# Input products of a recurrence made ahead of it and parked in HBM, and routing work spread over steps

**Profiler page.** How to read it: one execution, slowest core, us unless ns; L and a number is a source line. 1 busy time by engine, 2 the same in 40 slices (tenths; PEclk the granted TensorE clock), 3 DMA queues, 4 the chain that set the end, 5 groups by cost and what they waited for, 6 DMA issues and landing times.

```text
span 442.2 us, 14647 instructions
## 1 busy us (share of the span) xinstructions
PE 366.5 (83%) x5523; PEld 321.8 (73%) x5523; DVE 321.5 (73%) x1283; ACT 216.3 (49%) x628; POOL 148.0 (33%) x238
## 2 busy tenths in 40 slices
PE   3766765777767798999998799999987998999991
PEld 2545554556655687999987689988976988999991
DVE  6588777897887488777689887688788644654483
ACT  2243435745766455666653456654645442444430
POOL 5010010012663002720573066274003736700561
PEclk9999999995955699999999999999999998999996
DMA  5572480091104012552443233334313525644221
GB/s 157 187 208 87 135 202 2 15 285 36 38 34 110 2 26 64 113 94 67 90 80 80 55 103 98 75 83 102 84 44 62 150 66 105 145 102 73 62 73 54
DMA packets 79901, 40.36 MB, mean 91 GB/s; under 512 B 36915, under 2 KB 76503, under 8 KB 79834
## 3 DMA queue, kind: packets, MB, share of 16 engines
q1 hardware_dynamic: 75706, 31.04, 29.5%
q0 software_dynamic: 3840, 7.87, 6.4%
q10 hardware_dynamic: 288, 0.52, 0.4%
HBM read 11.37 MB, written 19.66 MB: 70 GB/s over the span
## 4 chain that ended last, share of the span: by engine, by line
PE 47%; DVE 29%; ACT 9%; issue 8%; DMA 3%; POOL 3%; POOLq 0%; DVEq 0%; ACTq 0%
PE gate_ps L1001 7%; PE z_ps L1097 5%; PE z_ps L1100 5%; PE z_ps L1104 5%; PE z_ps L1101 5%; PE eo_ps L1135 5%; PE eo_ps L1131 4%; PE eo_ps L1132 4%; DVE h_lo L880 4%; ACT tanh_c L604 4%; DVE uv L919 4%; DVE gates L922 3%; PE gate_ps L961 3%; DVE h_a L927 3%; ACT gates L595 3%
## 5 line engine op out<-in xcount | busy, mean ns | idle before, releaser
L880 DVE SCALAR_TENSOR_TENSOR h_lo<-z_ps,h_hi 128x512 f16<-128x512 f32 x136 | 93.2, 686 | 37.1 <-ACT h_hi L583 36.1
L583 ACT ACTIVATE h_hi<-z_ps 128x512 f16<-128x512 f32 x136 | 80.4, 591 | 62.4 <-PE z_ps L1104 60.8
L1100 PE MATMUL z_ps<-x_parts,w 128*128 128x128 f16 x544 | 101.5, 223 | 0.0
L1104 PE MATMUL z_ps<-x_parts,w 128*128 128x128 f16 x544 | 101.1, 223 | 0.0
L1101 PE MATMUL z_ps<-x_parts,w 128*128 128x128 f16 x544 | 101.1, 223 | 0.0
L1131 PE MATMUL eo_ps<-w,h_hi 128*128 (+1 forms) x544 | 100.9, 222 | 0.0
L1135 PE MATMUL eo_ps<-w,h_lo 128*128 (+1 forms) x544 | 100.7, 222 | 0.2 <-issue 0.2
L1132 PE MATMUL eo_ps<-w,h_hi 128*128 (+1 forms) x544 | 100.6, 221 | 0.0
L1001 PEld LDWEIGHTS gate_ps<-h_a,wh_parts 128*128 128x128 f16 x1016 | 40.7, 100 | 61.7 <-DVE h_a L927 59.8
L1001 PE MATMUL gate_ps<-h_a,wh_parts 128*128 128x32 f16 x1016 | 47.4, 182 | 44.7 <-DVE h_a L927 44.4
L546 POOL DMA_INDIRECT x_sorted<-x_row,place x60 | 59.5, 991 | 56.1 <-DVE place L863 40.0
(11 more groups left out here) (185 smaller groups left out, 696.2 us busy)
## 6 DMA issues: line engine op xcount, KB each, us to landing
eo_sorted<-taken SPq DMA_DIRECT2D x19, 256.0 KB
x_sorted<-zeros SPq DMA_DIRECT2D x3, 1472.0 KB, 8.2
x_all<-in_x_dram SPq DMA_DIRECT2D x32, 64.0 KB
w_raw<-in_L_ffn_ew_dram SPq DMA_DIRECT2D x2, 1024.0 KB, 7.8
x_rows<-x_row SPq DMA_DIRECT2D x8, 256.0 KB, 2.7
out_dram<-x_all SPq DMA_DIRECT2D x32, 64.0 KB
x_sorted<-zeros SPq DMA_DIRECT2D x1, 1216.0 KB, 12.2
hs<-in_L_ffn_ew_dram SPq DMA_DIRECT2D x4, 256.0 KB, 4.1
```

The lines of the kernel that those rows point to most:

```text
L583: nc.scalar.activation(h_hi[u % H_SLOTS][:, :], z_ps[u % Z_SLOTS][:, :], ACT.Relu).then_inc(s_relu, 1)
L880: nc.vector.scalar_tensor_tensor(h_lo[u % H_SLOTS][:, :], z_ps[u % Z_SLOTS][:, :], 0.0, h_hi[u % H_SLOTS][:, :], ALU.max, ALU.subtract).th ...
L1100: nc.tensor.matmul(out_k, w1[0][k][:, e, :], parts[:, 0, cols], start=False, stop=False, skip_group_check=True)
L1104: last = nc.tensor.matmul(out_k, w1[1][k][:, e, :], parts[:, 0, cols], start=False, stop=(k == KT - 1), skip_group_check=True)
```

**Timings so far.**

- median of 3 runs: 443.63 us
- the profiled execution's own time: 444.35 us
- its span in the trace: 442.2 us
- PE busy: 366.5 us (83%)
- DVE busy: 321.5 us (73%)
- ACT busy: 216.3 us (49%)
- POOL busy: 148.0 us (33%)
- mean granted clock of TensorE: 0.942
- moved by DMA: 40.36 MB

**Task.**

```python
xW = jnp.einsum('ntd,dk->tnk', x, Wx) + b
def step(carry, xw_t):
    prev_h, prev_c = carry
    a = xw_t + prev_h @ Wh
    i = jax.nn.sigmoid(a[:, :Hdim])
    f = jax.nn.sigmoid(a[:, Hdim:2 * Hdim])
    o = jax.nn.sigmoid(a[:, 2 * Hdim:3 * Hdim])
    g = jnp.tanh(a[:, 3 * Hdim:])
    next_c = f * prev_c + i * g
    next_h = o * jnp.tanh(next_c)
    return ((next_h, next_c), next_h)
...
normed = hidden_states * jax.lax.rsqrt(var + 1e-08) * norm_weight
shared = jnp.maximum(normed @ sw1 + sb1, 0.0) @ sw2 + sb2
...
probs = jax.nn.sigmoid(flat @ router_w.T)
scores, idx = jax.lax.top_k(probs, TOPK)
w = scores / (jnp.sum(scores, axis=-1, keepdims=True) + 1e-06)
...
h = jnp.maximum(jnp.einsum('td,edh->teh', flat, ew1) + eb1[None, :, :], 0.0)
eo = jnp.einsum('teh,eho->teo', h, ew2) + eb2[None, :, :]
routed = jnp.einsum('teo,te->to', eo, comb)
return shared + routed.reshape(b, s, -1)
```

**Modification.** The x product of groups 2 to 25 is made whole in steps 2 to 25, that of groups 26 to 31 in steps 47 to 52, in the PSUM banks of the experts' second layer: a transpose in the group's step, bias and four matmuls in the next, a ScalarE copy out in the one after. Groups 2 and 3 stay in SBUF; the others are stored to HBM, 256 KB each, fetched back over two more buffers, and copied by ScalarE into the gate bank two steps before the group starts. The loads of the second-layer weights, of expert biases and of later x stand between these stores in steps 4 to 21 instead of before the first step. In routing, the pairs of a chunk are compared by halves of it, the rest is split over more steps, and the shares are computed after the places.

```diff
@@ -113,22 +125,24 @@
 
 
...
+        self.rank, self.count, self.sort, self.place = {}, {}, {}, {}
         self.scatter = {}
         quads = [Quad(max(GS * QU * (q + 1) + 4, SPLIT_AT + 4), None, QU * q, QU) for q in range(G // QU)]
         for c in range(NC):
             end = GS * (first_group(c) + CHUNKS[c])
-            late = end >= T
-            self.compare[c] = end + 2
-            self.count[c] = end + (5 if late else 6)
-            at = self.count[c]
+            quick = c == 0
+            self.rank[c] = end + (3 if quick else 4)
+            self.count[c] = end + 5
+            self.sort[c] = end + (5 if quick else 6)
+            self.place[c] = end + (6 if quick else 8)
+            at = self.place[c]
             for i in range(CHUNKS[c]):
                 at += 2 if (at + 1) % GS == 0 and at + 1 < T else 1
                 self.scatter[first_group(c) + i] = at
...
-        self.compare[NC] = T + 2
+        self.rank[NC] = T + 4
         quads.sort(key=lambda q: (q.dense, q.ready, q.chunk is not None, q.chunk or 0, q.first))
         self.quads = quads
@@ -194,15 +212,46 @@
     return s // GS - 1 if s % GS == 0 and 0 < s <= T else None
 
 
-def turns_x(s):
-    g = s // GS + 2
-    return g if s % GS == 3 and g < G else None
-def primes(s):
+FIRST_EARLY, FIRST_PAUSE = 2, 26
+PAUSE = 47
+STAGES, RING = 2, 2
+def early_step(g):
+    return g if g < FIRST_PAUSE else PAUSE + g - FIRST_PAUSE
+def early_turn(s):
+    found = [g for g in range(FIRST_EARLY, G) if early_step(g) == s]
+    return found[0] if found else None
+def early_product(s):
+    return early_turn(s - 1)
+def early_take(s):
+    return early_turn(s - 2)
+def kept(g):
+    return g < FIRST_EARLY + RING
+def fills_bank(s):
 
     g = s // GS + 1
-    return (g, s % GS) if g < G else None
+    return g if s % GS == 2 and FIRST_EARLY <= g < G else None
+def fetch_step(g):
+    return max(GS * (g - 1 - RING) + 3, early_step(g) + 4)
+assert not any(PAUSE - 1 <= s <= PAUSE + G - FIRST_PAUSE for s in PLAN.unit_at)
 
 
 class Uses:
...
+            load_x(4)
...
-            for e in (SHARED, *range(E)):
-                sp.dma_start(w2_raw(slice(e, e + 1))[:, 0, :, :],
-                             (sw2 if e == SHARED else ew2[e]).rearrange("(k p) o -> p k o", p=128)).then_inc(s_w2_in, 16)
-            load_x(4)
-            sp.wait_ge(s_consts, 2)
-            load_x(5)
-            load_x(6)
+            def later_loads(s):
+                if 4 <= s < 8:
+                    if s == 4:
+                        load_w2(SHARED)
+                    load_w2(2 * (s - 4))
+                    load_w2(2 * (s - 4) + 1)
+                if 8 <= s < 12:
+                    load_group(16 + 2 * (s - 8), 5)
+                    load_group(17 + 2 * (s - 8), 5)
+                if 12 <= s < 18:
+                    (load_b2 if s % 2 else load_b1)((s - 12) // 2)
+                if 18 <= s < 22:
+                    load_group(24 + 2 * (s - 18), 6)
+                    load_group(25 + 2 * (s - 18), 6)
 
             for s in range(PLAN.end):
+                g = early_take(s)
+                if g is not None and not kept(g):
+                    sp.wait_ge(s_early_taken, g - FIRST_EARLY + 1)
+                    sp.dma_start(x_part[g], stage[g % STAGES][:, :]).then_inc(s_stage[g % STAGES], 16)
+                for g in range(FIRST_EARLY + RING, G):
+                    if fetch_step(g) == s:
+                        sp.wait_ge(s_stage[g % STAGES], 16 * staged_before(g % STAGES, max(i + 1 for i in range(FIRST_EARLY, G) if early_step(i) + 2 <= s)))
+                        sp.wait_ge(s_bank, g - RING - FIRST_EARLY + 1)
+                        sp.dma_start(ring[g % RING][:, :], x_part[g]).then_inc(s_ring[g % RING], 16)
+                later_loads(s)
@@ -607,6 +699,23 @@
                     act.wait_ge(s_rms, g + 1)
                     act.wait_ge(s_raw, g + 1)
                     nc.scalar.mul(x_row[:, g, 0, :], misc_ps[:, 0:D], rms[:, g:g + 1]).then_inc(s_hi, 1)
+                g = early_take(s)
+                if g is not None:
+                    act.wait_ge(s_early, g - FIRST_EARLY + 1)
+                    if kept(g):
+                        into = ring[g % RING]
+                    else:
+                        into = stage[g % STAGES]
+                        if g == FIRST_EARLY + RING:
+                            act.wait_ge(s_wx, 1)
+                            act.wait_ge(s_wh, 1)
+                        wait(act, s_stage[g % STAGES], 16 * staged_before(g % STAGES, g))
+                    nc.scalar.copy(into[:, :], eo_ps[g % 2][:, :]).then_inc(s_early_taken, 1)
+                g = early_turn(s)
+                if g is not None:
+                    act.wait_ge(s_early_turned, g - FIRST_EARLY + 1)
+                    wait(act, s_early, g - FIRST_EARLY - 1)
+                    nc.scalar.copy(x_t[g % 2][:, :], z_ps[0][:, 0:128]).then_inc(s_early_x, 1)
                 if s in PLAN.unit_at:
                     relu(*PLAN.unit_at[s])
                 if s in PLAN.out_at and PLAN.out_at[s].routed:
@@ -614,10 +723,14 @@
                 g = turns_rows(s - 1)
                 if g is not None:
                     nc.scalar.activation(probs[:, g, :], raw_logits[:, g, :], ACT.Sigmoid, scale=rms[:, g:g + 1]).then_inc(s_probs, 1)
-                g = turns_x(s)
+                g = fills_bank(s)
                 if g is not None:
-                    act.wait_ge(s_misc, MISC.of("x", g) + 1)
-                    nc.scalar.copy(x_t[g % 2][:, :], misc_ps[:, 0:128]).then_inc(s_misc_read, 1)
+                    if kept(g):
+                        act.wait_ge(s_early_taken, g - FIRST_EARLY + 1)
+                    else:
+                        act.wait_ge(s_ring[g % RING], 16 * fetched_before(g % RING, g + 1))
+                    act.wait_ge(s_gates_act, GS * (g - 1))
+                    nc.scalar.copy(gate_ps[g % 2][:, :], ring[g % RING][:, :]).then_inc(s_bank, 1)
                 for j in part_step(s, 0):
                     part = PARTS[j]
@@ -787,92 +900,111 @@
                     dve.wait_ge(s_part[j], 4)
                     nc.vector.scalar_tensor_tensor(b_raw[:, part, :], part_mid[j % 2][:, 0:n, :], below[:, 1:2], b_raw[:, part, :], ALU.mult, ALU.add).then_inc(s_part[j], 1)
 
+            def compare(c, h, at):
+                g0, n = halves(c)[h]
+                i0 = g0 - first_group(c)
+                p = probs[:, g0:g0 + n, :]
+                own, other = p.unsqueeze(3).broadcast_to([128, n, E, E]), p.unsqueeze(2).broadcast_to([128, n, E, E])
+                more, same = above[:, i0:i0 + n, :, :], equal[:, i0:i0 + n, :, :]
+                done = c * PAIRS + h * PAIRS // 2
+                if at == 0:
+                    dve.wait_ge(s_probs, g0 + n)
+                    dve.wait_ge(s_consts, 3)
+                    nc.vector.tensor_tensor(more, other, own, ALU.is_gt).then_inc(s_pairs, 1)
+                    nc.vector.tensor_tensor(same, other, own, ALU.is_equal).then_inc(s_pairs, 1)
+                if at == 1:
+                    dve.wait_ge(s_pairs, done + 2)
+                    nc.vector.tensor_tensor(same, same, before[:, :, :].unsqueeze(1).broadcast_to([128, n, E, E]), ALU.mult).then_inc(s_pairs, 1)
+                    dve.wait_ge(s_pairs, done + 3)
+                    nc.vector.tensor_tensor(more, more, same, ALU.add).then_inc(s_pairs, 1)
+            def rank_half(c, h):
+                g0, n = halves(c)[h]
+                i0 = g0 - first_group(c)
+                dve.wait_ge(s_pairs, c * PAIRS + (h + 1) * PAIRS // 2)
...
             def route(c, s):
 
...
-                    then(nc.vector.tensor_tensor(above[:, 0:ng, :, :], other, own, ALU.is_gt))
...
+                if s == PLAN.rank[c]:
+                    rank_half(c, 1)
+                    dve.wait_ge(s_route, r0 + 2)
+                    if c < NC:
+                        nc.vector.memset(mask[:, ng, :], 0.0)
...
-                    dve.wait_ge(s_route, c * ROUTE + 15)
+                if c < NC and s == PLAN.sort[c] + 1:
...
-                    dve.wait_ge(s_misc_read, use + 1)
+                if c < NC and s == PLAN.place[c]:
+                    dve.wait_ge(s_misc_read, MISC.of("counts", c) + 1)
                     then(nc.vector.tensor_tensor(picked[:, :, 0:ng, :], chosen[:, :, 0:ng, :],
...
-                if s == PLAN.count[c] + 1:
+                if c < NC and s == PLAN.place[c] + 1:
...
+                if s == (PLAN.rank[c] + 2 if c == NC else PLAN.place[c] + 2):
+                    r1 = r0 + (6 if c == NC else 15)
+                    dve.wait_ge(s_route, r1)
+                    then(nc.vector.scalar_tensor_tensor(total[:, 0:ng], scores[:, 0, 0:ng], EPS_TOP, scores[:, 1, 0:ng], ALU.add, ALU.add))
...
-                nc.tensor.matmul(gate_ps[g % 2][:, :], bias[:, ROW_B, :], picks[:, :, :].rearrange("p k c -> p (k c)"),
+            def start_bank(bank):
```

(155 more changed lines are left out.)

37 lines of the change are left out of this document (8 added, 29 removed).

**After the run.** Change in run time: +5.4%.

The changed kernel takes 466.05 us (median of 4 runs, 465.44 to 468.04) beside 442.12 us for the kernel before on the same chip: a ratio of 1.0543, 95% interval 1.0472 to 1.0613. It is 5.4% slower.

What follows compares the result with a forecast made beforehand. The prediction took the matmul engine to bound the recurrence step once units run. Its terms summed as 443.6 - 17 + 10 = 436.6 us; it forecast 436.5 us, with 425 to 448 us to hold 8 times in 10.

Steps and rivals of the forecast that it cites:

- Waits for a stage, 1 us: In the recurrence, 256 KB stores a step meet loads on DMA engines already busy 0.58; waits cost 1 us.
- The way named as the strongest to end slower: Stores queue behind weight loads, ScalarE waits 1 us in each of 24 recurrence steps, clock falls for longer: 452 us.
- Comparisons split over steps, 3 us gained: In routing, chunk comparisons, five operations of about 0.69 us, are split over steps; three chunks inside the recurrence gain 3 us.
- A quarter product each step is worth 14 us once the experts' layers (units) run: Steps 2 to 124 lose about 0.37 us of matmul-engine work each; of 25 us possible, 14 us remain as gain.
- Whole products cost 5 us in steps 2 to 25: In steps 2 to 25, a 1.5 us product and a 0.6 us ScalarE copy cost 0.2 us a step, 5 us.
- Six products in steps 47 to 52 cost 3 us: Near 120 to 140 us, at granted clock 0.52, six more products, doubled in time, outlast the engine's idle: 3 us.
- The last chunk's places come later, 1 us: In routing, chunk 3's places come two or three steps later, costing 1 us.
- the sum of 436.6 us: Whole kernel: 443.6 us less 17 us of gains plus 10 us of costs gives 436.6 us.

**Why the prediction was wrong.**

The main cause of the 23.9 us is two waits of about the same size, neither of them in the sum at its size. ScalarE waits inside the recurrence for a stage, an SBUF buffer for a product on its way to HBM, whose store has not landed: with six stages instead of two 13.3 us come back. And TensorE waits in front of a chunk's counts, which moved to a step in which their PSUM bank is still to be read: with the counts one step later 16.4 us come back. With both the kernel took 435.9 us against 441.8 us for the kernel before. Together they are more than the loss, since the rest of the change gains.

- *Waits for a stage, 1 us.* This term failed. It was set by how busy the DMA engines were, 0.58. What decides is the time from issue to landing, 3.0 us in the median and up to 6.1 us, against the 4.1 us after which a stage is wanted again, and SyncE's program, in which a store stands behind a fetch's wait for the newest store of its stage (12.9 us of waits with two stages, 2.1 us with six) and behind the issue of two loads of more than 0.5 us each. ScalarE stood still 12.3 us, and six stages, which shorten both its wait and that of the fetches, gave back 13.3 us. The way named as the strongest to end slower, stores behind loads and ScalarE waiting, is the one that came, as half of the outcome. Its price of 452 us does not follow from its own terms: 1 us in each of 24 steps on top of 436.6 us makes about 460 us. The second loss was not seen.
- *Comparisons split over steps, 3 us gained.* This term failed too, by what it left out. The prediction looked at the length of the comparisons and not at the step of the counts, which the same lines of the plan moved from end + 6 to end + 5 for all four chunks (end is the first step behind a chunk's own; all four are compared inside the recurrence, not three). There TensorE waits up to 4.4 us until VectorE has read the bank, and the expert layer that stands behind the counts in its program starts late: a step of 7 to 8 us each. The new routing put alone on the kernel before cost 21.9 us. With the counts back at end + 6 the spread does gain: with two stages and the early products, the new routing took 449.7 us and the old one 452.8 us, 3.1 us less. Steps 28 to 127 were 5.7 us shorter, and what lies behind step 127 was 3.7 us longer.
- *A quarter product each step is worth 14 us once the experts' layers (units) run.* The mechanism held, but the gain was little more than half. With the early products and the old routing the steps from 60 to 127 took 166.2 us against 174.2 before, 8.0 us. TensorE's own part shrank as said, 0.28 us of x product in a step, but a step has a floor in the round from h over the gates to h: the median of steps 66 to 90 fell only from 2.35 to 2.05 us, where a step without units takes 2.0 to 2.1 us before as well.
- *Whole products cost 5 us in steps 2 to 25.* Too much: with no wait for stages steps 0 to 28 took 63.8 us against 60.6, 3.2 us. One product takes TensorE 0.22 us for the bias and 1.05 us for the four matmuls, and fits in large part into the time in which it waited for h.
- *Six products in steps 47 to 52 cost 3 us.* Right: 2.7 us from step 46 to step 53.
- *The last chunk's places come later, 1 us.* Too little. What lies behind step 127 took 105.5 us before and 108.1 us with the new routing alone, 2.6 us more; beside the early products the new routing made it 3.7 us longer. How much of this the places make was not separated.

So the sum of 436.6 us came out near the kernel with both repairs (435.9 us), but with a term off by 6 us and others by 2 to 3 us in either direction, which is partly luck. It counted the work that moved and missed the two places where an engine that works in program order is made to wait inside the recurrence.

**What to carry to other kernels.**

When work is parked in memory inside a loop, compare the time from issue to landing, with what stands ahead of it in the issuing engine's program, with the time after which the buffer is wanted again; the share of busy DMA, 0.58 here, did not tell of it. A fetch should wait for the store of what it fetches, not for the newest store that shares its semaphore. When a plan moves an operation by a step, list who still has to read its buffer in that step, and on an engine in program order count everything behind the wait. A change of two halves needs each half run alone: here the two alone cost 33.3 us and together 23.9 us.

**What the runs showed of the hardware.**

The issue of a load of 64 KB of x took SyncE 0.57 us in the changed kernel between stores, and 18.0 us for 23 of them in a row, 0.78 us each, with the x loads put ahead of the first step, while a 256 KB store took 0.35 us in the median. There the issue of 16 more of these loads ahead of the first store held it back by 10.6 us, though its product had been copied out 10.5 us before. The Trainium skill, DMA: Bandwidth & Descriptors, section "Issuing engines are not separate DMA queues", calls the time on the sequencer usually small relative to the DMA itself; here it was long enough to decide when a store went out.

The granted clock of TensorE falls with the waits. Stretches of the changed kernel, and last one of the kernel with six stages (PE, PEld, DVE, ACT, POOL busy, PEclk, DMA share, GB/s):

```profile
36.00:40.00 4.00, 2.44 (x27) 1.96 (x25) 1.79 (x9) 1.93 (x6) 0.00 (x0) 1.00 0.27 83
40.00:44.00 4.00, 0.87 (x15) 0.73 (x15) 0.88 (x3) 0.39 (x1) 0.00 (x0) 0.54 0.48 165
44.00:48.00 4.00, 3.50 (x25) 3.16 (x26) 1.84 (x9) 2.24 (x9) 0.75 (x2) 0.50 0.34 119
...
40.00:44.00 4.00, 3.72 (x45) 3.09 (x44) 3.38 (x17) 2.89 (x11) 0.75 (x2) 1.00 0.67 241
```

TensorE stood nearly still from 40 to 44 us behind ScalarE's wait, and the clock went from 1.00 to about half (1.2 of 2.4 GHz), so the products after the wait ran at half speed: busy 3.50 of 4 us from 44 to 48. With six stages it was busy 3.72 of 4 us from 40 to 44 at a clock of 1.00. So the 13.3 us of the stages hold the waits and the lower clock that comes with them; the two were not separated. Over the whole run the same 5523 matmuls kept TensorE busy 363.4 us in the changed kernel, at a mean clock of 0.897, and 354.5 us with both repairs, at 0.936.
